# First heads of a sequence filter and feed-forward kernel: weight parts in another order, low parts on another engine, fp32 LoRA

**Profile.** The page is one execution under the profiler, slowest core; times in us unless marked ns, Lnnn a source line. Parts: engine busy times, 40 slices in busy tenths (PEclk is TensorE's granted clock), DMA queues, the critical chain, the costliest instruction groups (busy, mean ns, idle before and its releaser), DMA issues.

```text
span 1211.8 us, 22377 instructions
## 1 busy us (share of the span) xinstructions
PE 1188.4 (98%) x6580; PEld 1142.2 (94%) x6580; DVE 790.8 (65%) x2392; ACT 647.9 (53%) x1559; POOL 539.5 (45%) x516
## 2 busy tenths in 40 slices
PE   6979999999999999999999999999999999999998
PEld 5779999999999999999999999999999999999998
DVE  7966766666666666666666666666667666666563
ACT  6554555455474554555455474554555455464450
POOL 1354534446364354534546354354534546354331
PEclk8989999999999999999999999999999999999999
DMA  6522332332332332332332332322332322322310
GB/s 240 164 80 82 123 109 74 121 106 76 121 106 76 121 101 82 121 99 83 121 99 83 121 98 84 121 97 85 121 96 86 121 96 87 121 95 87 122 40 35
DMA packets 57797, 124.31 MB, mean 103 GB/s; under 512 B 6576, under 2 KB 31920, under 8 KB 57776
## 3 DMA queue, kind: packets, MB, share of 16 engines
q1 hardware_dynamic: 57632, 123.53, 31.6%
q0 software_dynamic: 144, 0.52, 0.2%
HBM read 81.46 MB, written 33.69 MB: 95 GB/s over the span
## 4 chain that ended last, share of the span: by engine, by line
PE 94%; DVE 3%; ACT 2%; issue 1%; DMA 0%; DVEq 0%
PE ps_base L1076 65%; PE ps_y L1062 7%; PE ps_base L1096 7%; PE ps_y L1069 6%; PE ps_u L1052 6%; PE ps_h L1091 1%; PE ps_h L1044 1%; DVE w_lo L772 1%; DVE state L796 0%; ACT ps_y L533 0%; DVE small L703 0%; ACT ps_y L532 0%; ACT w_hi L488 0%; DVE u_lo L777 0%; DVE small L699 0%
## 5 line engine op out<-in xcount | busy, mean ns | idle before, releaser
L1076 PE MATMUL ps_base<-w_hi,y_hi 128*128 128x384 f32 x1524 | 526.4, 345 | 2.6 <-DVE w_lo L772 1.1
L1076 PE MATMUL ps_base<-w_lo,y_hi 128*128 128x384 f32 x1524 | 516.0, 339 | 0.0
L1076 PE MATMUL ps_base<-w_hi,y_lo 128*128 128x384 f32 x1524 | 515.4, 338 | 0.0
L1076 PEld LDWEIGHTS ps_base<-w_hi,y_hi 128*128 128x128 f32 x1524 | 286.3, 188 | 8.3 <-DVE w_lo L772 1.5
L297 POOL TENSOR_TENSOR s_lo<-state,s_hi 128x384 fp32r<-128x384 f32 x126 | 162.6, 1291 | 288.4 <-ACT s_hi L538 285.9
L1076 PEld LDWEIGHTS ps_base<-w_lo,y_hi 128*128 128x128 f32 x1524 | 286.5, 188 | 0.2
L1076 PEld LDWEIGHTS ps_base<-w_hi,y_lo 128*128 128x128 f32 x1524 | 286.5, 188 | 0.0
L303 POOL TENSOR_TENSOR y_lo<-ym,y_hi 128x512 fp32r<-128x512 f32 x63 | 85.0, 1349 | 313.8 <-ACT y_hi L554 313.8
L796 DVE TENSOR_TENSOR state<-state,ps_y 128x128 f32<-128x128 f32 x384 | 110.3, 287 | 144.0 <-ACT ps_y L533 141.9
L532 ACT ACTIVATE ps_y<-state,tab 64x128 f32<-64x128 f32 x384 | 140.5, 366 | 106.0 <-DVE state L796 102.2
L554 ACT ACTIVATE y_hi<-ym 128x512 fp32r<-128x512 f32 x127 | 78.4, 635 | 148.0 <-DVE ym L813 148.0
(11 more groups left out here) (145 smaller groups left out, 1600.9 us busy)
## 6 DMA issues: line engine op xcount, KB each, us to landing
xt_slot<-in_xt_dram SPq DMA_DIRECT2D x64, 512.0 KB, 3.9
slots<-in_x_dram SPq DMA_DIRECT2D x64, 512.0 KB, 3.7
out_dram<-slots SPq DMA_DIRECT2D x63, 512.0 KB, 2.9
toep<-k_dram SPq DMA_DIRECT2D x64, 128.0 KB, 3.1
tab<-comb SPq DMA_DIRECT2D x126, 64.8 KB, 3.1
w_words<-in_w_all_dram SPq DMA_DIRECT2D x8, 580.0 KB, 9.0
k_dram<-k_split SPq DMA_DIRECT2D x32, 2.0 KB
bias_rows<-in_b_base_dram SPq DMA_DIRECT2D x1, 512.0 KB, 6.1
```

The lines of the kernel that those rows point to most:

```text
L1076: mm = pe.matmul(ps_base[s][:, 0:SEG[s + 1] - SEG[s]], y[:, j % 2, c, :], w[:, c, SEG[s]:SEG[s + 1]], start=(c == begin and n == 0), stop= ...
```

**Old kernel.**

- time, median of 3: 1213.92 us (1213.73 to 1214.08)
- profiled execution: 1213.51 us, span 1211.8 us
- TensorE busy (matmul): 1188.4 us, 98%
- VectorE / ScalarE / GpSimd busy: 790.8 (65%) / 647.9 (53%) / 539.5 us (45%)
- chain that ended last: TensorE 94%, VectorE 3%, ScalarE 2%
- TensorE busy per 10 us, 30 to 100 us: 10.00, 8.04, 9.03, 6.09, 7.85, 10.00, 10.00
- granted clock of the same stretches: 1.00, 1.00, 1.00, 1.00, 0.66, 1.00, 1.00
- head 1's convolution, first product to the input product behind it: 47.61 to 50.29 us, 2.68 us
- head 2's convolution, the same: 72.15 to 77.02 us, 4.87 us

**Computes.**

```python
H, N, B, L = 64, 64, 128, 1024        # heads, modes, rows, length; x is (B, H, L)
mask = arange(L) < length[:, None]
u = x * mask                                              # per head a causal convolution
K = 2 * Re(sum_n Cs[h, n] * exp(dtA[h, n] * arange(L)))   # its taps, for every head
y = (causal_conv(u, K) + u * D[:, None]) * mask
base = y @ W_base.T + b_base                              # 1024 x 1024
logits = y @ W_router.T                                   # 8 experts, top 2, softmax -> w
h = einsum('td,erd->ter', y, A)                           # 8 experts x rank 16 = 128
lora = einsum('ter,te,eor->to', h, w, B) * 2
out = x + base + lora
```

**Change tried.** On the queues of the first heads only, save for the decay, which is done this way in every group:

- decay: ScalarE takes exp of position times a per-partition scale, twice, in place of a GpSimd product and one exp.
- head 0 gets queues of its own on VectorE and ScalarE; chunks 4 to 7 of `MADE` stand between steps of head 2's state, behind the sums of head 0.
- head 1's `s_lo` is made by VectorE (GpSimd before); its `y_lo` halves change engines, second half first.
- the bias of heads 0 and 1 is added by an accumulating transfer (head 0 alone before).
- head 0's LoRA products are three plain fp32 ones, on `hwt_words` and `b2_words`; the split of `b2` moves to head 1.
- TensorE: head 1 does its bank 0 of chunks 0 to 3 ahead of the convolution of head 2.
- the first Toeplitz block is loaded ahead of the table of head 1, and `turn_g(1)` stands behind half of head 0's convolution.

```diff
 # GpSimd
-            decay_argument(0)
             low_f(pool, 0, 0)
             low_f(pool, 1, 1)
             pool.wait_ge(bias_in, 16)
-            pool.wait_ge(x_loaded[0], 16)
-            low_states(pool, 1, 0)
-            pool.dma_start(x_slot(0), bias_rows[:], accum_op=ALU.add).then_inc(first_biased, 16)
+            for j in (0, 1):
+                pool.wait_ge(x_loaded[j], 16)
+                pool.dma_start(x_slot(j), bias_rows[:], accum_op=ALU.add).then_inc(first_biased[j], 16)
             def head(i, j, t=None):
-                if j == 0 and t is not None:
-                    decay_argument(t + 1)
-                if i_left(i, 1):
+                first = isinstance(i, int) and i == 0
+                if i_left(i, 1) and not first:
                     low_states(pool, i + 1, 1)
                 if i_left(i, 2):
                     low_f(pool, i + 2, j + 2)
-                if i_left(i, 1):
-                    low_y(pool, i + 1, j + 1, 1)
+                if first:
+                    low_y(pool, 1, 1, 0, 4)
+                elif i_left(i, 1):
+                    low_y(pool, i + 1, j + 1, 1, 2 * i + 4)
...
 # ScalarE
             def group_decay(g):
-                act.wait_ge(decay_arg, g + 1)
-                act.activation(decay[:], decay[:], ACT.Exp).then_inc(sincos_ready, 1)
+                act.wait_ge(cur_ready, g + 1)
+                act.activation(decay[:, 0, :], pos[:], ACT.Exp, scale=cur[:, 0, 0:1])
+                act.activation(decay[:, 1, :], pos[:], ACT.Exp, scale=cur[:, 0, 1:2]).then_inc(sincos_ready, 1)
...
+            cross_terms(1, 1, 3)
             split_state(1, 0)
+            for c in range(4, NV):
+                cross_terms(1, 1, c)
+            split_state(1, 1)
+            weight_high(MADE[4])
+            group_sincos(1)
+            preload(ACT.Exp)
+            act.wait_ge(below_ready, 1)
+            act.activation(weight[:], below[:], ACT.Exp).then_inc(weight_ready, 1)
+            group_decay(1)
+            weight_high(MADE[5])
+            act.wait_ge(hw_turned, 1)
+            act.activation(hwt_words[:], ps_h[:, 0:P], ACT.Copy, scale=SCALING).then_inc(hwt_hi_ready, 1)
+            first_state(2)
+            split_y(1, 1, 1, 3)
+            split_y(1, 1, 0, 4)
+            cross_terms(2, 2, 1)
+            cross_terms(2, 2, 2)
+            weight_high(MADE[6])
+            cross_terms(2, 2, 3)
+            weight_high(MADE[7])
+            cross_terms(2, 2, 4)
+            split_state(2, 0)
+            split_u(3, 3, 32)
+            act.wait_ge(tab_loaded[3], 32)
+            split_g(3)
+            split_f(3)
+            cross_terms(2, 2, 5)
+            cross_terms(2, 2, 6)
+            split_state(2, 1)
...
 # VectorE
+            state_open(1, 1, 3)
+            angle_step(1, 0)
+            angle_step(1, 1)
+            state_close(1, 3)
+            state_open(1, 1, 4)
+            angle_step(1, 2)
+            angle_step(1, 3)
+            state_close(1, 4)
+            state_open(1, 1, 5)
+            low_states(dve, 1, 0)
+            state_close(1, 5)
+            state_open(1, 1, 6)
+            angle_step(1, 4)
+            state_close(1, 6)
+            angle_step(1, 5)
+            low_states(dve, 1, 1)
+            for n in range(6, ANGLE_STEPS):
+                angle_step(1, n)
+            split_u(2, 2)
+            split_g(2)
+            route(0)
+            mask_y(1, 1)
+            mask_y(1, 0)
+            low_y(dve, 1, 1, 1, 3)
+            sum_out(0, 0, 0)
+            state_open(2, 2, 1)
+            sum_out(0, 0, 1)
+            state_close(2, 1)
+            state_open(2, 2, 2)
+            sum_out(0, 0, 2)
+            state_close(2, 2)
+            weight_low(MADE[4])
+            for c in range(3, 6):
+                state_open(2, 2, c)
+                weight_low(MADE[c + 2])
+                state_close(2, c)
+            state_step(2, 2, 6)
 # VectorE, head 1, behind mask_y(2, 0), mask_y(2, 1) and low_y
+                if second:
+                    dve.wait_ge(b2_hi_ready, 1)
+                    dve.wait_ge(lora_done, 3)
+                    dve.scalar_tensor_tensor(out=b2_lo[:], in0=b2_words[:], scalar=SCALING, in1=b2_hi[:].bitcast(F32),
+                                             op0=ALU.mult, op1=ALU.subtract).then_inc(b2_lo_ready, 1)
...
 # TensorE
+            def plain_lora(s):
+                a, b = LSEG[s], LSEG[s + 1]
+                pe.matmul(ps_base[s][:, 0:b - a], hwt_words[:], b2_words[:, a:b], start=False, stop=True,
+                          skip_group_check=True).then_inc(lora_done, 1)
...
 # head 0
                     next_products()
+                    linear(0, 1, PARTED[:2])
                     turn_hw(0)
-                    linear(0, 1, PARTED)
-                    pe.wait_ge(b2_lo_ready, 1)
+                    linear(0, 1, PARTED[2:])
+                    pe.wait_ge(b2_in, 16)
+                    pe.wait_ge(hwt_hi_ready, 1)
+                    for s in SEGS:
+                        plain_lora(s)
 # head 1
                     mm.then_inc(h_done, 1)
+                    linear(j, 0, PLAIN, PARTED[0], PLAIN[-1])
                     next_products()
-                    linear(j, 0, PLAIN[:2], PARTED[0], PLAIN[-1])
+                    linear(j, 1, PLAIN[:2], PARTED[0], PLAIN[-1])
                     turn_hw(i)
-                    linear(j, 0, PLAIN[2:], PARTED[0], PLAIN[-1])
-                    linear(j, 1, PLAIN[:2], PARTED[0], PLAIN[-1])
+                    pe.wait_ge(b2_lo_ready, 1)
```

More of the change, by code:

```diff
@@ L130, in s4d_lora_ffn @@
         hwt_lo = sb("hwt_lo", [P, P], F32R)
+        hwt_words = sb("hwt_words", [P, P])
         cur = sb("cur", [P, 6, GP])
@@ L197, in s4d_lora_ffn @@
         angle_ready = sem("angle_ready")
-        decay_arg = sem("decay_arg")
         sincos_ready = sem("sincos_ready")
@@ L218, in s4d_lora_ffn @@
         x_biased = sem("x_biased")
-        first_biased = sem("first_biased")
+        first_biased = [sem(f"first_biased{i}") for i in range(2)]
         u_hi_ready = sem("u_hi_ready")
@@ L298, in low_states, with low_y @@
                                  ALU.subtract).then_inc(s_lo_ready, 1)
-        def low_y(engine, i, j, half):
-            engine.wait_ge(y_hi_ready, 2 * i + half + 1)
+        def low_y(engine, i, j, half, splits):
+            engine.wait_ge(y_hi_ready, splits)
             c = slice(half * HALF, (half + 1) * HALF)
@@ L355, in _ @@
             store_k(0)
+            sp.wait_ge(k_stored, 32)
+            load_toep(0, 0)
             sp.wait_ge(comb_ready, 1)
             load_tab(1)
-            sp.wait_ge(k_stored, 32)
-            load_toep(0, 0)
             load_toep(1, 1)
@@ L549, in late_states, with split_y @@
                 split_state(i, 1)
-            def split_y(i, j, half, counts=1):
-                act.wait_ge(y_masked, 2 * i + half + 1)
+            def split_y(i, j, half, masks, counts=1):
+                act.wait_ge(y_masked, masks)
                 c = slice(half * HALF, (half + 1) * HALF)
@@ L569, in _ @@
             split_u(0, 0, 16)
+            act.wait_ge(const_ready, 2)
             group_decay(0)
@@ L613, in _ @@
             split_f(1)
-            split_y(0, 0, 1, 2)
+            split_y(0, 0, 1, 2, 2)
             weight_high(MADE[3])
@@ L623, in _ @@
             split_f(2)
+            cross_terms(1, 1, 3)
             split_state(1, 0)
+            for c in range(4, NV):
[27 more added lines that the diff above has]
+            split_state(2, 1)
+            act.wait_ge(const_ready, 7)
+            act.activation(parity_r[:], parity[:], ACT.Copy).then_inc(parity_ready, 1)
             def head(i, j, t=None):
-                if i_left(i, 1):
+                if i_left(i, 1) and not (isinstance(i, int) and i == 1):
                     late_states(i + 1, j + 1)
-                first = isinstance(i, int) and i == 0
                 if j == 0 and t is not None:
-                    if not first:
-                        preload(ACT.Sin)
+                    preload(ACT.Sin)
                     group_sincos(t + 1)
@@ L640, in head @@
                     group_decay(t + 1)
-                if first:
+                if isinstance(i, int) and i == 1:
                     act.wait_ge(b2_in, 16)
                     act.activation(b2_hi[:], b2_words[:], ACT.Copy, scale=SCALING).then_inc(b2_hi_ready, 1)
-                    split_hw(i)
                 if i_left(i, 1):
[L646 to L661, removed]
+                    split_y(i + 1, j + 1, 0, 2 * i + 3)
+                    split_y(i + 1, j + 1, 1, 2 * i + 4)
+                split_hw(i)
+                if i_left(i, 2):
                     early_states(i + 2, j + 2)
@@ L671, in head @@
                     split_f(j + 3)
-            for j in range(UNROLL):
+            for j in range(1, UNROLL):
                 head(j, j, 0)
@@ L850, in sum_out @@
                 if n == 0:
-                    if isinstance(i, int) and i == 0:
```

(39 more changed lines are left out.)

**Forecast.** TensorE was taken to set the end, so only the first three heads and the engines feeding it there counted. Gains of 11 + 0.3 less about 5.9 gave 5.4 us; forecast 1208.5 us, range 1205.3 to 1211.4.

**Outcome.** New time over old: 0.9967, so close to no change.

The changed kernel takes 1210.16 us (median of 7 runs, 1207.52 to 1210.28) against 1213.44 us for the kernel before (7 runs, 1212.63 to 1214.08): ratio 0.9967, 95% interval 0.9955 to 0.9979. The medians lie 3.3 us apart; the ratio goes by all runs, whose means, 1209.39 and 1213.39 us, lie 4.0 us apart. The runs of the new kernel lie further apart (2.8 us) than those of the old one (1.5 us).

What follows compares the result with a forecast made beforehand.

Steps and rivals of the forecast that it cites:

- weaving the last four weight chunks between the steps of head 2's state: First three heads: removes TensorE idling of 8.8 us and some 2.1 us of lower clock, about 11 us to win.
- the prediction had 6 to 8: Head 2's convolution: starts near 68 us with 2.1 us of products already done, about 6 to 8 us further on.
- The forecast gave back 5.9 us in other places: First three heads: about 5.9 us subtracted from the gains for delayed routing, new TensorE waits and fp32 LoRA.
- TensorE's wait of 1 to 2 us for head 0's turned weights: Head 0 on TensorE: a wait of 1 to 2 us for its turned weights, counted as given back.
- VectorE's two low states: VectorE's queue: making two low states there delays routing, counted as given back, with no separate size.
- GpSimd's decay product: At the start: removing this product from GpSimd was worth perhaps 0.3 us.
- The wait for head 1's turned weights: Near 72 us: head 1's LoRA waits 2 to 3 us for the LoRA matrix's split, moved behind other VectorE work.
- The fp32 LoRA's price on TensorE: Head 0's LoRA products: plain fp32 costs some 0.2 us more TensorE time.
- TensorE's 12 products ahead of the convolution: Ahead of head 2's convolution: 12 products, 2.1 us, would already be done when it starts.
- The transfer of head 1's bias: Replaces the GpSimd addition beside which one VectorE weight part took 2.03 us instead of 1.37.

**Why the prediction was right in direction and in part for other reasons.**

The prediction was 1208.5 us; measured were 1210.16 us, 3.3 us below the kernel before. The time lay in its range and the main mechanism was right. But it left GpSimd's queue out, had the place and the cause of the waits that follow wrong, and its closeness is in part luck.

**The main cause: the order in VectorE's and ScalarE's queues.** The prediction said that weaving the last four weight chunks between the steps of head 2's state takes away TensorE's waits of 0.73, 0.76, 1.14 and 4.17 us. This holds. With that order put back alone the kernel took 1212.57 us, not to be told from the kernel before (ratio 0.9995, 0.9986 to 1.0004): 2.4 us more than the change by the medians, 3.2 by the means, and its fastest run (1210.72 us) was slower than the slowest of the change (1210.28). In the trace head 2's convolution began at 65.84 us with 2.1 us of products already done, 8.4 us further on than before; the prediction had 6 to 8.

**The step that was missing: GpSimd's queue.** The prediction replayed VectorE's queue only. The convolution needs the low part of head 2's last four states, and GpSimd makes it behind the tables of the next group of heads, which took it from 61.8 to 70.3 us, while the high part had been there since 65.07 us. TensorE idled 3.63 us in the middle of the convolution, and the six instructions behind it ran at 1.2 GHz, 1.3 us more. In the kernel before the same tables ran (65.1 to 73.6 us), but the high part came so late (72.0 us) that only 0.2 us of a weight load's wait was put down to GpSimd. With both low parts of head 2's states made on VectorE the kernel took 1207.67 us, 2.5 us less than the change (2.1 by the means, and the runs of the two overlap). That is the part of the gain that GpSimd's queue took back. In the two profiles it is only about 0.5 us (an estimate, with the 1.0 us of the next paragraph taken out of the 1.5 us between them), because the next wait grew to 3.49 us and the clock fell behind it as well.

**What was taken for it.** The forecast gave back 5.9 us in other places, though the terms that it names add up to 3.2 to 5.2 us; no run shows the rest. TensorE's wait of 1 to 2 us for head 0's turned weights did not come. VectorE's two low states took 0.55 and 0.69 us, but stood in gaps of the state's chain, and GpSimd's decay product no longer ran beside the steps around them (the angle steps of 0.60 and 0.93 us became 0.29 us each). So routing ended at 51.72 us, as before (51.69). Even that was late by chance: from 30 to 33 us the profile of the change has a granted clock of 0.52, five of six altered kernels with the same work up to there had 1.00, and in them head 0's weights were turned about 1.0 us sooner after its convolution. The wait for head 1's turned weights, forecast as 2 to 3 us because of the LoRA matrix's split, was 1.16 us. The split set at most 0.42 us of it: with the split moved to where VectorE idles, 0.74 us were left, and the time was 1210.46 us. It was the next wait in line: once GpSimd's was gone, it measured 3.49 us, and there the split and the taps' low part did stand ahead of the low part that was missing (70.62 to 73.16 us on VectorE). The fp32 LoRA's price on TensorE was right: 53.00 to 54.72 us, 1.72 us, against 54.36 to 55.86 us, 1.50 us, in split form. A wait put at nothing and waits put too high partly cancelled, and that is luck: the forecast gave back 5.9 us, the trace 6.5 us (4.97 of waits, 1.3 of clock, 0.2 of fp32), for the most part elsewhere.

**What the single parts were worth.** The prediction gave the fp32 LoRA only a cost. It also takes the matrix's split (1.22 us) and a low part (0.28 us) off VectorE where that engine has no slack: with the split form back the kernel took 1211.54 us, 1.4 us more (2.3 by the means). TensorE's 12 products ahead of the convolution gain 0.9 us by the medians (1211.04 us without) and 2.0 by the means. The gains of these parts and of the order overlap: each one taken out alone loses more than its share, and they do not add up to the whole. The transfer of head 1's bias was counted among the gains because a weight part had taken 2.03 us beside GpSimd's addition. With the addition back on GpSimd that weight part took 2.39 us instead of 1.36 and GpSimd's low states came some 1.0 us later, but the kernel took 1209.49 us, which these runs cannot tell from the change: what the transfer is worth, 0 to about 1 us, stays open.

**The start.** Head 0's convolution began 0.79 us earlier. 0.39 us of that is the parameters' transfer, which happened to land earlier (2.79 against 3.18 us); some 0.3 us is VectorE's second angle step, 0.59 us beside GpSimd's decay product and 0.29 us without, as forecast. No run isolated it.

**The sum in the traces**, at head 2's linear layer: 8.76 us of waits and 2.2 us of low clock gone, 0.8 us from the start, against 4.97 us of new waits, 1.3 us of low clock behind the new wait, 1.4 us of low clock at 30 to 35 us and 0.2 us for the fp32 products: 3.9 us, where the trace has 4.10. The 1.4 us at 30 us are not the change's alone, as five of the six altered kernels did not show them.

**What to carry to other kernels.**

When work is pulled forward on one engine, replay every in-order queue that the next product needs, not only the fullest: here a low part of about 1.3 us stood behind 8.5 us of tables that nobody needed soon. An operation that another engine slows down can cost on a third one: a weight part slowed by 1.0 us moved GpSimd's low states by as much. Before two profiles are compared, look whether a stretch ahead of the change ran at another clock in one of them: here that was worth 1.0 us, as much as some of the effects that were asked for. And a wait that is read from a trace is often not the last one there: behind GpSimd's 3.63 us stood 3.49 us on VectorE, so that taking it away gave 2 to 2.5 us and not 3.6 plus the lost clock.

**What the runs showed of the hardware.**

**VectorE and GpSimd block each other, in either direction.** With head 1's bias on GpSimd, its addition ran from 54.47 to 56.88 us; a weight part that VectorE began at 55.72 us ended at 58.11 us, 1.23 us after the addition, which is nearly its 1.36 us alone. The other way round, GpSimd's low states took 2.33 us beside the 1.22 us of the LoRA matrix's split, and 1.26 us alone. The Trainium skill, SBUF — State Buffer, section "Who interferes with whom", says that a VectorE instruction with two inputs in SBUF contends with a GpSimd instruction that reads SBUF, and that this contention is an exclusive lock. Both cases here agree with that, and not with a shared bandwidth: the instruction that held on took its usual time (2.41 and 1.22 us), and the other was longer by 1.03 and 1.07 us.

**Low clock behind a wait.** TensorE idled 3.63 us and then ran 2.8 us at 1.2 GHz in the changed kernel; with head 2's low states on VectorE it idled 3.49 us and then ran about 5 us at 0.50 of its clock. A similar idle time had a price of 1.3 us in one and 2.3 us in the other, so a wait taken away or moved changes the time by more or less than itself. Kernels with the same work up to there also show or do not show such a stretch at 30 us; these stretches are a likely reason for the spread of 2.8 us among the changed kernel's runs: the two fastest (1207.52 and 1208.12 us) had a mean granted clock of 0.997 and 0.995, the other five 0.993 to 0.994. No run isolated that.

**Plain fp32 products.** Three fp32 products over 1024 columns took 1.72 us and nine split ones 1.50 us. The Trainium skill, FP8 and Floating Point Precision, section "TensorE Precision Notes", has true fp32 go through the array four times. The trace agrees in size: divided by four, 1.72 us are 0.43 us a pass, near the 0.50 us of each of the three split products over these columns. So the split form saves TensorE only an eighth, and here, where the split itself has to be made on a full engine, the plain one was cheaper: 1210.16 against 1211.54 us.
